# Block mix and effective weight in the other order, on transposed input tiles

### What is the reference?

```python
# x: (128 samples, 32 channels, 512), float32
att   = softmax(mlp(cond))                              # 128 x 8
agg_w = einsum('bk,koi->boi', att, weight)              # a 32x32 channel mix of each sample
agg_b = att @ bias_k
y     = einsum('boi,bih->boh', agg_w, x) + agg_b[:, :, None]
# base product + low-rank update (rank 40) through a Fourier matrix, all linear in y:
# folded to y @ Weff + b_base, Weff = wbT + enc^T (sum of the masked coefs) F
x = x + y @ Weff + b_base
z = grouped_conv1d(x, weight, taps=9, groups=4) + ctx[:, :, None] + bias
h = silu(act_quant(z) @ ternary(w1).T) * (act_quant(z) @ ternary(w3).T)
x = x + act_quant(h) @ ternary(w2).T
```

### Which lines change?

- The host gives a second, transposed copy of x. Its high part is copied by ScalarE and its low part made by VectorE; 12 matmuls multiply it with Weff (u = x Weff).
- ScalarE copies the high part of u out of PSUM, VectorE makes the low part. Then three matmuls of 512 columns multiply the block-diagonal mix matrix with u. VectorE builds that matrix for each tile, high and low part at once, from a compact form and a mask.
- The two bias matmuls of a tile become one: rows hold the three bf16 parts of agg_b and ones, against colb, which holds the column sums of Weff and b_base, each in bf16 parts.
- The fold: F is loaded in 4 chunks, each split in high and low; coefs x F takes 12 fp32r matmuls in place of 4 in float32; sum and split of Weff go by chunks, all on VectorE and ScalarE. The absolute sums of w1 are taken in steps 1 and 2 in place of ahead of them.
- The order of each engine's work per step changes, and the quantisation of a tile comes two steps later on VectorE.

```diff
@@ ScalarE @@
+            def x_high(t):
+                s = t % 2
+                act.wait_ge(xt_loaded[s], 16 * (t // 2 + 1))
+                if t >= 2:
+                    act.wait_ge(u_mm, t - 1)
+                nc.scalar.copy(xr[s][0][:], xt[:, s]).then_inc(xr_high, 1)
+
+            def u_split(t):
+                act.wait_ge(u_mm, t + 1)
+                if t >= 1:
+                    act.wait_ge(x1_mm, t)
+                nc.scalar.copy(us[0][:], ps[:, t % 2, :]).then_inc(u_high, 1)
...
-            weight_sum(0, 0)
-            weight_sum(0, 1)
...
+            for t in range(1, TILES):
+                if t >= 2:
+                    split_x1(t - 2)
+                if t >= 3:
+                    add_bias(t - 3)
                 weight_share(t, 0)
-                split_x1(0, t - 1)
+                u_split(t)
+                if t + 1 < TILES:
+                    x_high(t + 1)
                 weight_share(t, 1)
@@ VectorE @@
-            def evac_y(k, d):
-                t = 4 * k + d
-                high, low = (part[:].rearrange("p r c -> p (r c)") for part in yT)
-                dve.wait_ge(yT_mm, t + 1)
-                V.tensor_copy(high, ps[:, d % 2, :]).then_inc(yhigh_done, 1)
-                dve.wait_ge(yhigh_done, t + 1)
-                V.tensor_tensor(low, ps[:, d % 2, :], high.bitcast(FP32), ALU.subtract).then_inc(yT_ev, 1)
+            def x_low(t):
+                s = t % 2
+                dve.wait_ge(xr_high, t + 1)
+                V.tensor_tensor(xr[s][1][:], xt[:, s], xr[s][0][:].bitcast(FP32), ALU.subtract).then_inc(xr_low, 1)
+
+            def u_rest(t):
+                dve.wait_ge(u_high, t + 1)
+                V.tensor_tensor(us[1][:], ps[:, t % 2, :], us[0][:].bitcast(FP32), ALU.subtract).then_inc(u_low, 1)
+
+            def build_mix(t):
+                if t >= 1:
+                    dve.wait_ge(x1_mm, t)
+                V.tensor_tensor(mixr[:], mixc[:, :, t, :].rearrange("p h (one o) -> p h one o", one=1)
+                                .to_broadcast([P, 2, TB, CH]),
+                                mask[:].rearrange("p (h j o) -> p h j o", h=1, o=1).to_broadcast([P, 2, TB, CH]),
+                                ALU.mult).then_inc(mix_built, 1)
...
+            dve.wait_ge(colsum_mm, 1)
+            link(V.tensor_copy(colb[0:3 * CH, :], ps[0:3 * CH, COLSUM_BANK, :]))
+            link(V.tensor_tensor(colr[0:2 * CH, :], ps[0:2 * CH, COLSUM_BANK, :], colb[0:2 * CH, :], ALU.subtract))
+            link(V.tensor_copy(colb[0:2 * CH, :], colr[0:2 * CH, :]))
+            link(V.tensor_tensor(colr[0:CH, :], colr[0:CH, :], colb[0:CH, :], ALU.subtract))
+            V.tensor_copy(colb[0:CH, :], colr[0:CH, :]).then_inc(colb_done, 1)
...
-            def dve_step(k, d, b=True, a=True, c=True, q=True, z=True, w=None):
-                if q:
-                    absmax_z(k, d - 2)
-                if b:
-                    add_residual(k, d)
-                if c:
-                    low_x1(k, d - 1)
-                if a:
-                    evac_y(k, d + 1)
-                if z:
-                    quantise_z(k, d - 3)
-                if q:
-                    row_scale(k, d - 2)
+            def dve_step(t):
+                late = t - 1 >= SIGN_AT[2]
+                if t >= 5:
+                    quantise_z(t - 5)
+                if late:
+                    weight_ternary(t - 1)
+                if t >= 1:
+                    if t - 1 >= STAGE0:
+                        dve.wait_ge(w_free, 2 * PH + 1 + (t - 1 - STAGE0) // 2)
+                    add_residual(t - 1)
+                    build_mix(t)
...
+                if t >= 2:
+                    low_x1(t - 2)
+                if t >= 4:
+                    row_scale(t - 4)
+                if t >= 3:
+                    absmax_z(t - 3)
+                if not late:
+                    weight_ternary(t - 1)
+                u_rest(t)
+                if t + 1 < TILES:
+                    x_low(t + 1)
@@ TensorE @@
-            for c in range(PH):
-                last = mm(ps[0:RANK, 4, :], cfs[:, 0, c * RANK:(c + 1) * RANK], ft_sb[:, c, :],
-                          start=(c == 0), stop=(c == PH - 1))
-            last.then_inc(g_mm, 1)
+            for c in range(PH):
+                pe.wait_ge(fold_low, c + 1)
+                for n, (cn, fn) in enumerate(((0, 0), (0, 1), (1, 0))):
+                    last = mm(ps[0:RANK, 7, :], cfsr[cn][:, c * RANK:(c + 1) * RANK], weff[fn][:, c, :],
+                              start=(c == 0 and n == 0), stop=(c == PH - 1 and n == 2))
+            last.then_inc(g_mm, 1)
...
-                mm(o, sel[:], rows, start=True, stop=False)
                 for r in range(PH):
-                    last = mm(o[:, r * P:(r + 1) * P], xs[:, d % U1, r, :], mixw[:, t, :],
-                              start=False, stop=(r == PH - 1))
-                last.then_inc(yT_mm, 1)
...
-                mm(o, sel[:], bb3[:], start=True, stop=False)
...
+                    for n, (xn, wn) in enumerate(((0, 0), (0, 1), (1, 0))):
+                        last = mm(o, xr[s][xn][:, r, :], weff[wn][:, r, :],
+                                  start=(r == 0 and n == 0), stop=(r == PH - 1 and n == 2))
+                last.then_inc(u_mm, 1)
...
+            def mix(t):
+                o = ps[:, 2 + t % 2, :]
+                pe.wait_ge(u_low, t + 1)
+                pe.wait_ge(mix_built, t + 1)
+                if t >= 2:
                     pe.wait_ge(x1_done, t - 1)
...
+                for n, (mn, un) in enumerate(((0, 0), (0, 1), (1, 0))):
+                    mm(o, mixr[:, mn].rearrange("p j o -> p (j o)"), us[un][:], start=(n == 0), stop=False)
+                if t == 0:
+                    pe.wait_ge(colb_done, 1)
+                    pe.wait_ge(ld_rows, 16 * 9)
+                mm(o, rows[:, t * P:(t + 1) * P], colb[:], start=False, stop=True).then_inc(x1_mm, 1)
...
-            def pe_step(k, d, c=True, q=True, z=True, w=None):
-                ffn0(k, d)
-                if q:
-                    transpose_max(k, d - 2, w)
-                mix(k, d + 1)
-                if z:
-                    spread_scale(k, d - 3)
-                if c:
-                    conv(k, d - 1)
...
+            through_weff(0)
+            sum_weff()
+            through_weff(1)
+            mix(0)
+            for t in range(2, TILES):
+                mix(t - 1)
+                through_weff(t)
+                if t >= 4:
+                    spread_scale(t - 4)
+                if t >= 3:
+                    transpose_max(t - 3, MEAN_AT.index(t) if t in MEAN_AT else None)
+                if t == 2:
+                    pe.wait_ge(mix_ev, 16)
+                if t == 3:
+                    pe.wait_ge(ctxb_ev, 1)
+                conv(t - 2)
```

More of the change, by code:

```diff
@@ L95, in cut @@
             return region[:, used[0] - n:used[0]]
[L97 to L101, removed]
+        rows = cut(TILES * P // 2).bitcast(BF16)
+        mixc = cut(2 * TILES * CH).rearrange("p (h t o) -> p h t o", h=2, t=TILES)
+        xt = cut(2 * H).rearrange("p (s r c) -> p s r c", s=2, r=PH)
+        xs = cut(2 * H).rearrange("p (s n) -> p s n", s=2)
+        x1p = [cut(TB * (Q + 2)).rearrange("p (b q) -> p b q", b=TB) for s in range(2)]
+        zs = cut(TB * Q).rearrange("p (b q) -> p b q", b=TB)
+        zb = [cut(TB * Q).rearrange("p (b q) -> p b q", b=TB) for s in range(2)]
         zqn = cut(TB * Q).bitcast(BF16).rearrange("p (s n) -> p s n", s=2)
+        ctxb = cut(BATCH)
         used[0] = 0
@@ L161, in build @@
         cbs = x1_all[:, 16, 448:496].bitcast(BF16).rearrange("p (k n) -> p k n", k=3)
-        toep_raw = zs[:].rearrange("p b q -> p (b q)")[:, 0:SLOTS * CH].rearrange("p (s c) -> p s c", s=SLOTS)
+        cfsr = [part[:].rearrange("p b q -> p (b q)")[:, 0:PH * RANK] for part in x1s]
+        toep_raw = zs.rearrange("p b q -> p (b q)")[:, 0:SLOTS * CH].rearrange("p (s c) -> p s c", s=SLOTS)
         toep_taps = toep_raw[:, PH - 1:SLOTS, :].rearrange("p (e r) c -> p e c r", r=PH)
@@ L180, in build @@
         ld_coef = sem("ld_coef")
-        ld_fold = sem("ld_fold")
+        ld_fold = [sem(f"ld_fold{c}") for c in range(PH)]
+        fold_high, fold_low = sem("fold_high"), sem("fold_low")
+        cfs_high = sem("cfs_high")
         ld_wb = sem("ld_wb")
@@ L265, in _, with load_taps @@
             sp.dma_start(mk_sb, masks).then_inc(ld_coef, 16)
-            sp.dma_start(xs[:, 0], x[0]).then_inc(x_loaded[0], 16)
-            sp.dma_start(ft_sb, fT).then_inc(ld_fold, 16)
-            sp.dma_start(enc_sb, enc).then_inc(ld_fold, 16)
+            for c in range(PH):
+                sp.dma_start(ft_sb[:, c, :], fT[:, c, :]).then_inc(ld_fold[c], 16)
+            sp.dma_start(enc_sb, enc).then_inc(ld_wb, 16)
+            sp.dma_start(xt[:, 0], xT[0]).then_inc(xt_loaded[0], 16)
             sp.dma_start(wb_sb, wbT).then_inc(ld_wb, 16)
[L270 to L280, removed]
```

(182 more changed lines are left out.)

289 lines of the change are left out of this document (133 added, 156 removed).

### What did one profiled run look like?

How to read it: one execution, slowest core, us unless ns; L and a number is a source line. 1 busy time by engine, 2 the same in 40 slices (tenths; PEclk the granted TensorE clock), 3 DMA queues, 4 the chain that set the end, 5 groups by cost and what they waited for, 6 DMA issues and landing times.

```text
span 495.9 us, 7603 instructions
## 1 busy us (share of the span) xinstructions
PE 471.5 (95%) x2273; PEld 307.9 (62%) x2305; DVE 403.9 (81%) x837; ACT 223.8 (45%) x399; POOL 14.6 (3%) x52
## 2 busy tenths in 40 slices
PE   4969999999999999999997999999999999999996
PEld 2357777777777877777864455555555555555553
DVE  5674899779987889987768888888888888888885
ACT  2344653635545255521243445544455445554541
POOL 4020000000000000000000000000000000000000
PEclk9979999999999999999999899999999999999999
DMA  8253376445664333433231353343433344334433
GB/s 276 84 191 75 88 203 192 97 106 140 173 182 106 92 85 91 106 84 91 55 69 33 59 93 96 85 91 90 100 87 75 90 100 95 77 79 100 100 74 90
DMA packets 98968, 52.06 MB, mean 105 GB/s; under 512 B 67827, under 2 KB 91635, under 8 KB 98692
## 3 DMA queue, kind: packets, MB, share of 16 engines
q1 hardware_dynamic: 96324, 43.36, 36.9%
q10 hardware_dynamic: 2624, 8.46, 5.2%
HBM read 19.62 MB, written 8.39 MB: 56 GB/s over the span
## 4 chain that ended last, share of the span: by engine, by line
PE 80%; DVE 14%; issue 2%; DMA 2%; ACT 1%; SPq 1%; DVEq 0%
PE ps L975 29%; PE ps L990 15%; PE ps L901 14%; PE ps L911 11%; PE ps L885 5%; DVE up_q L712 3%; DMA x_all<-in_enc 2%; PE ps L929 1%; DVE yT L592 1%; DVE zs L682 1%; PE ps L883 1%; PE ps L859 1%; DVE zmax L650 1%; PE ps L924 1%; DVE region L249 1%
## 5 line engine op out<-in xcount | busy, mean ns | idle before, releaser
L975 PE MATMUL ps<-up_q,zq_all 128*128 128x464 bf16 (+1 forms) x768 | 156.4, 360 | 3.7 <-DVE region L753 3.7
L975 PEld LDWEIGHTS ps<-up_q,zq_all 128*128 (+1 forms) x768 | 87.1, 114 | 69.0 <-issue 5.9
L901 PE MATMUL ps<-weff,yT 128*128 128x512 f32 x384 | 101.4, 413 | 1.7 <-DVE yT L594 1.7
L901 PEld LDWEIGHTS ps<-weff,yT 128*128 128x128 f32 x384 | 73.7, 192 | 15.3
L528 ACT ACTIVATE region<-region,gst 128x1376 f32<-128x1376 f32 x31 | 44.8, 1446 | 82.1 <-DVE gst L768 82.1
L990 PE MATMUL ps<-down_q,region 128*128 128x512 bf16 (+1 forms) x336 | 78.0, 379 | 1.4 <-ACT region L553 0.5
L911 PE MATMUL ps<-x1s,toep 128*128 128x512 f32 x288 | 75.9, 408 | 0.7 <-DVE x1s L671 0.7
L520 ACT ACTIVATE region<-ps,rowdeq 128x464 f32<-128x464 f32 (+1 forms) x96 | 59.6, 635 | 33.5 <-PE ps L975 33.5
L753 DVE SCALAR_TENSOR_TENSOR region<-ps,rowdeq,region 128x464 f32<-128x464 f32 (+1 forms) x96 | 66.2, 690 | 2.0
L756 DVE TENSOR_REDUCE gmax<-region 128x1 f32<-128x464 f32 (+1 forms) x96 | 60.6, 631 | 3.3
L911 PEld LDWEIGHTS ps<-x1s,toep 128*128 128x128 f32 x288 | 51.8, 188 | 12.1 <-DVE x1s L671 1.2
(11 more groups left out here) (128 smaller groups left out, 379.8 us busy)
## 6 DMA issues: line engine op xcount, KB each, us to landing
region<-in_x SPq DMA_DIRECT2D x32, 256.0 KB, 3.1
x1p<-x_all SPq DMA_DIRECT2D x128, 64.0 KB, 2.2
out<-x_all SPq DMA_DIRECT2D x56, 128.0 KB, 1.7
x_all<-in_fw ACTq DMA_DIRECT2D x8, 688.0 KB, 4.2
x_all<-in_fw ACTq DMA_DIRECT2D x5, 512.0 KB, 3.9
x_all<-in_fT SPq DMA_DIRECT2D x1, 1024.0 KB
x_all<-in_wbT SPq DMA_DIRECT2D x1, 1024.0 KB, 10.2
out<-x_all SPq DMA_DIRECT2D x4, 256.0 KB, 2.1
```

Of the source, the lines that this page charges most:

```text
L901: last = mm(o, yT[yn][:, r, :], weff[wn][:, r, :], start=False, stop=(r == PH - 1 and n == 2))
L975: last = mm(ps[:, bank + half, 0:width], zq_all[:, t, :, r], up_q[half][:, r, c0:c0 + width], start=(r == 0), stop=(r == PH - 1))
```

### How fast was the old version?

| | |
|---|---|
| median of 3 runs | 496.39 us (495.77 to 496.82) |
| the profiled execution, its time | 497.63 us |
| its span | 495.9 us |
| PE busy | 471.5 us (95%) |
| DVE busy | 403.9 us (81%) |
| ACT busy | 223.8 us (45%) |
| share of the chain that ended last | PE 80%, DVE 14%, DMA 2% |
| product with Weff, 384 matmuls (L901) | 101.4 us busy |
| convolution, 288 matmuls (L911) | 75.9 us busy |
| mix, 256 half matmuls in float32 (L885) | 35.4 us busy |
| copy of y's high part, its low part (L592, L594, 32 each) | 22.1 and 22.2 us busy |

### What happened to the run time?

Change in run time: +2.2%.

The changed kernel takes 509.02 us (median of 4, 504.3 to 511.9) against 496.61 us (495.8 to 497.7) for the kernel before, a ratio of 1.022 with a 95% interval of 1.014 to 1.029. It is slower by 11 to 12 us (10.8 by the ratio, 12.4 by the medians), where I had forecast 5 us faster; the time lies outside my range. The profiled execution was the quickest of the four, 504.3 us with a span of 502.1 us, so the traces (495.9 against 502.1) show only 6.2 us of the loss.

A forecast was written before the change was run, and what follows sets the result against it. TensorE bounds the first stage, but VectorE would come to set the step: steps net near zero, start 4 to 5 us earlier, crossing zero. Predicted 491.5 us, 8 times in 10 between 484 and 499.

The forecast's parts named there:

- Most of TensorE's saving will not arrive: First-stage steps: of TensorE's 0.48 us less per step, 15 us over 32 tiles, most is lost because VectorE sets the step.
- the 0.48 us a step: First-stage step on TensorE: loses 1.20 and about 0.24 us of matmuls, gains about 0.96; 6.58 us against 7.06.
- the steps that also make w1 and w3 ternary: Eight first-stage steps with ternary passes: VectorE is full at about 7.3 us, so they lose 0.25 us.
- The start gains 4 to 5 us, because the fold goes by chunks: Start, before tile 1: with the fold pipelined by chunks, tile 1's residual, at 40.79 us, comes 4 to 5 us earlier.
- The crossing at zero: Passage from the first stage to the second: no change in time, put at zero.
- The other side: Longer VectorE queue holds every first-stage step at 7.3 us: 7 us lost against 4 gained, 499 us; slower had chance 0.19.

### Why was the prediction wrong, and what it had right?

The whole forecast gain, 4 to 5 us, stood on the start; the steps and the crossing were put near zero.

**The main cause, which no term of the sum held: the second copy of x fills the DMA engines.** The change reads x once more, transposed, 256 KB for each tile. While w3 loads (70 to 100 us), the DMA engines were busy 0.57 of the time before and 1.03 after; w3's parts landed after 7.7 us in place of 4.0. ScalarE waits for them, and later for w2's, ahead of the copy of u (the product of x with Weff) that TensorE's mix needs, so steps 9 and 17 took 9.56 and 8.01 us in place of 6.90. With the transposed load cut to one partition, and every instruction and wait left in place, the kernel took 502.04 us, 5.1 above the kernel before in place of 11.2 to 12.4: by the medians, 6 to 7 of some 12 us. In the traces tile 31's residual came at 251.92 us with the load cut, against 256.34 and 259.25 in the two of the changed kernel. My account counted engine work and named no transfer. The profile before showed that most of these steps have idle DMA engines on average; the stretch in which w3 loads is the one where a step could have been lost.

**The clock adds to the waiting.** In one trace the gap before the mix was 3.58 us, TensorE's granted clock was 0.79 and 0.78 in the next two windows of 4 us, and the next product took 4.70 in place of 3.10 us. The eight executions of the changed kernel go by their mean clock: 499.0 us at 0.993, 504.3 at 0.990, 507.0 to 508.3 at 0.983 to 0.976, 508.5 to 511.9 at 0.973 to 0.970. None of this was in my forecast. But the clock is not the larger part of what the load costs: with the load cut the mean clock was 0.982 to 0.983, and these executions took 500.8 to 502.2 us, where the changed kernel took 507.0 and 507.7 at 0.983. That gaps alone make the scatter was not tested, and one thing stays open: the untraced execution of 499.0 us is quicker than all four with the load cut, so how often the full waits occur isn't known.

**"Most of TensorE's saving will not arrive": right, and nearly for the reason given.** I had put VectorE's work from the residual to the absolute maximum at 3.4 us, TensorE's wait for it at 0.4 us, and the net of all steps near zero. That work took 3.45 us (166.53 to 169.98). TensorE waits twice, for the scale (0.62 us) and for the maximum (0.15 us), and the plain step (one without ternary weight work) is 6.84 to 6.90 us against 6.89. With nothing changed but the convolution put ahead of these waits, plain steps fell to 6.35 us and the kernel to 500.54 us; with the transposed load cut as well, to 493.33 from 502.04 us. So the 0.48 us a step that I had worked out from the matmuls is there (0.5 measured). The absolute levels were off: I took 7.06 us for the plain step from a step with ternary work, and plain steps before are 6.89. For the steps that also make w1 and w3 ternary I expected 7.3 against 7.06; measured are 7.18 against 7.32, a gain where I had a loss. The 24 steps to tile 31 that aren't long gained 2.3 us.

**"The start gains 4 to 5 us, because the fold goes by chunks": wrong by its sign.** The residual of tile 0, the add that marks its step, came 5.2 us later (39.10 against 33.94), tile 1's 2.6 (43.35 against 40.79), tile 4's 2.0. Two steps failed. The chunks shorten the fold by little: its first product starts 3.5 us later, behind the mix-weight matmuls that used to follow it, and takes 5.34 us against 5.45, and the last split of Weff ends 0.7 us sooner. The larger step is what stands between tile 0's product with Weff and its residual. That product starts 5.2 us sooner (25.54 against 30.74), but behind it come, priced at nothing: eight matmuls for the column sums (1.99 us), tile 1's whole product with a wait of 1.50 us, only then tile 0's mix, and VectorE's five passes that split the column sums. With these five passes left out tile 0 came 2.0 us earlier and tile 1 at 40.64 us, as before the change, and the kernel took 506.18 us. So the passes account for tile 1's delay. That the order of the matmuls ahead of tile 0's mix ate the forecast gain is read from the trace; it was not tried by itself.

**"The crossing at zero": wrong by 2.3 us.** From tile 31's residual to the first down product the kernel takes 30.39 us in place of 28.06 at the same granted clock (0.94 in both); in the five variants of the changed kernel that were measured it takes 31.4 to 31.9, at a clock of 0.89. The quantisation of a tile comes later on VectorE than before, so one more row scale and one more maximum, some 1.9 us, are left for it after the last residual. TensorE idles 2.84 us for the scale right there, and 2.6 to 2.9 us in every trace of the changed kernel and its variants, where before it idles at most 0.4 us at a time in the 10 us after the residual. No run changed that order alone, so the cause is argued from the traces and not shown.

**The other side.** I had named a way to 499 us, a VectorE queue that holds every step at 7.3. It did not occur; the loss came by another road.

### What carries over to other kernels?

An operand that is read a second time to spare a transpose is paid for in DMA time. Look for the window with the fullest DMA engines, not the mean of the span (two queues at 42.3% and 6.4% here), and ask which engine queue waits there and what stands behind it. When a change makes the limiting engine faster, check what it will then wait for, and whether independent work (here nine matmuls) stands behind that wait: putting it first made 6.8 us of difference by the medians, and 8.7 with the transposed load cut, with no instruction saved. When a product is made to start sooner, count what the new order puts between it and the first result. Moving a wait does not cure the resource that is late.

### What did the runs show of the hardware that I had not expected?

- A gap of some microseconds on TensorE costs differently from one execution to the next: after TensorE had idled 2.17 us in one trace the granted clock of the next 5 us was 1.00, and 12 matmuls took 3.1 us; after 3.58 us in another the clock was 0.66 from 101 to 106 us, and they took 4.70.
- At the start of the changed kernel, the records give a granted clock of 1.00 until 22 us, while matmuls of 512 columns in fp32r stand 0.43 us apart (12 in 5.34 us) and later ones 0.25. In the run with the weight work moved the same twelve took 4.33 us. The spacing, not the clock's record, tells the speed there.
- DMAs on different queues slowed one another: the transposes of z landed in 6.5 us in place of 3.0 with the load of the second x beside them, and in 3.0 again with it cut.
